# Compressed-attention masks cut to a round's blocks, with a new order of transfers and loads around the first rounds

## The edit

- The mask of the blocks seen takes 17 rows in place of 64, the same for all rounds: 16 rows for the blocks inside the span and one for all later ones. The compressed keys `A_Kc` get a copy for each span T, with the pattern of rows that belongs to it. The mask is loaded once per buffer, not in each round.
- The memory key moves from the last to the first column. Block scores, compressed maxima, selection, the rows of the bias that are sent, and the rows of the selected maxima's matmul cover only `blocks_of(r)` blocks: 16, 32, 48 or 64.
- The bias is made by one VectorE operation; GpSimd's addition is gone.
- Block scores come ahead of the compressed maxima in the plan. In the first rounds the plan puts window maxima and half of the selected maxima ahead of both, and the first scores ahead of all of them.
- The window keys of round 0 and one mask are requested by ACT. Two of the four query writes move from the end of the projection into attention. SyncE no longer waits there for the compressed values: the matmuls that read them do.
- The raw ternary weights, `w_out` and the second half of the keys are requested in round 1, other weights in round 3, in place of round 0 and the head.
- Some tiles of the projection share memory, and GpSimd clears the rows of `A_Q` that the shorter bias does not write.

```diff
-def load_seen(eng, I, A, r):
-
-    T, _ = round_of(r)
-    eng.dma_start(A["Qc"][r % NBC][R_BLK:R_MAX].rearrange("r u g t -> r (u g) t"),
-                  I["qc_rows"].bitcast(BF16)[:, SPAN * T:SPAN * T + SPAN].unsqueeze(1)
-                  .broadcast_to([NBLK, SLOTS * GA, SPAN])).then_inc(A["s_lc"][r % NBC], 16)
+def seen_rows(eng, I, Qc, sem):
+
+    eng.dma_start(Qc[R_BLK:C_MAX].rearrange("r u g t -> r (u g) t"), I["qc_rows"].bitcast(BF16).unsqueeze(1)
+                  .broadcast_to([C_MAX - R_BLK, SLOTS * GA, SPAN])).then_inc(sem, 16)
...
-                write_queries(0)
+                sp.wait_ge(pool.sem, pool.at(0, "rl0"))
+                write_queries(sp, S, A, 0)
                 sp.wait_ge(A["s_kd"], 32)
                 load_keys(sp, S, A, 0)
                 sp.wait_ge(A["s_qd"][0], 32)
                 load_compressed(sp, S, A, 0)
                 load_queries(sp, S, A, 0, 0)
                 load_queries(sp, S, A, 0, 1)
-                write_queries(1)
+                sp.wait_ge(pool.sem, pool.at(0, "rl1"))
+                write_queries(sp, S, A, 1)
 
                 sp.wait_ge(dve.sem, dve.at(0, "cklo"))
                 for row, part in enumerate(K_PARTS):
-                    sp.dma_start(A["Kc"][DA * row:DA * row + DA], cks[:, part]).then_inc(A["s_cmp"], 16)
-                write_queries(2)
-                write_queries(3)
+                    sp.dma_start(A["Kc"][DA * row:DA * row + DA].rearrange("r T u n -> r T (u n)"),
+                                 cks[:, part].rearrange("p h n -> p (h n)").unsqueeze(1)
+                                 .broadcast_to([DA, QT // 2, COLS])).then_inc(A["s_cmp"], 16)
                 sp.wait_ge(s_vs, 32)
-                sp.wait_ge(A["s_cmp"], 16 * 6)
-                sp.wait_ge(A["s_vc"], 16 * 2)
-                sp.wait_ge(A["s_qd"][1], 32)
...
                 po.wait_ge(dve.sem, dve.at(0, "cva"))
-                po.wait_ge(s_w["mem"], 16)
                 for hp in range(2):
-                    nc.gpsimd.dma_start(A["Vc"][NBLK * hp:NBLK * hp + NBLK, hp, :, 0:DA], cv[:]).then_inc(A["s_vc"], 16)
+                    nc.gpsimd.dma_start(A["Vc"][NBLK * hp + 1:NBLK * hp + NBLK, hp, :, 0:DA], cv[:]).then_inc(A["s_vc"], 16)
...
-SEL_STEPS = (["mem", "imax", "chi", "clo", "esum", "thr"] + [f"top{t}" for t in range(8)] + ["above", "kept", "sought"]
+SEL_STEPS = (["mem", "imax", "esum", "thr"] + [f"top{t}" for t in range(8)] + ["chi", "clo", "above", "kept", "sought"]
              + [f"rep{t}" for t in range(8)] + ["sel"])
...
+def blocks_of(r):
+
+    return SPAN // BLK * (r // 2 + 1)
...
-    comps = [(1.25, "comp", w, 0), (1.25, "comp", w, 1), (1.5, "imp", w, 0)] if w < ROUNDS else []
+    cost = 0.2 + blocks_of(w) / 64
+    comps = [(cost, "imp", w, 0), (cost, "comp", w, 0), (cost, "comp", w, 1)] if w < ROUNDS else []
     fine = [(0.15 + n * ng * P * (t + 1) / 960.0, "fine", v, i)
             for i, (u, t, g, ng, n) in enumerate(fine_items(v // 2))] if v < ROUNDS else []
+    half = len(fine) // 2
     if r <= 0:
-        return wins[:2] + comps + wins[2:] + fine
-    half = len(fine) // 2
+        return wins + fine[:half] + comps + fine[half:]
...
-    first = [(1.25, "comp", 0, 0), (1.25, "comp", 0, 1), (1.5, "imp", 0, 0)]
+    first = [(1, "imp", 0, 0), (1, "comp", 0, 0), (1, "comp", 0, 1)]
...
-        lo = STEP_AT[SLOTS * r] - (AHEAD if r else 0)
+        lo = STEP_AT[SLOTS * r] - (AHEAD if r else -1.5)
...
-                sp.wait_ge(A["s_k"][0], 16 * 6)
-                window_key_rows(0)
-                load_window_keys(sp, A, 0)
-                load_seen(sp, I, A, 1)
+                sp.wait_ge(A["s_qd"][1], 32)
                 load_compressed(sp, S, A, 1)
                 bias_rows(0, 0)
                 bias_rows(0, 1)
                 comp_max_rows(0)
+                load_queries(sp, S, A, 1, 0)
+                load_queries(sp, S, A, 1, 1)
                 window_rows(sp, I, Q[1], s_wr)
-                load_queries(sp, S, A, 1, 0)
                 max_rows(0)
-                window_key_rows(1)
+                window_key_rows(sp, 1)
                 load_window_keys(sp, A, 1)
-                load_queries(sp, S, A, 1, 1)
+                for i in (2, 3):
+                    write_queries(sp, S, A, i)
+                sp.wait_ge(s_zr, 1)
                 bias_rows(1, 0)
                 bias_rows(1, 1)
                 comp_max_rows(1)
-                load_seen(sp, I, A, 2)
+                seen_rows(sp, I, Qc[2], s_sr[2])
                 load_compressed(sp, S, A, 2)
-                window_key_rows(2)
-                sp.wait_ge(A["s_qd"][2], 32)
-                sp.wait_ge(A["s_qd"][3], 32)
-                load_keys(sp, S, A, 1)
+                window_key_rows(sp, 2)
                 for r in range(ROUNDS):
                     n = SLOTS * r
                     if r + 2 < ROUNDS:
@@ -949,11 +957,18 @@
                             sp.wait_ge(A["s_k"][1], 16 * 6)
                         load_window_keys(sp, A, r + 2)
                     if r + 3 < ROUNDS:
-                        load_seen(sp, I, A, r + 3)
+                        if r == 0:
+                            seen_rows(sp, I, Qc[3], s_sr[3])
+                        if r == 1:
+                            sp.wait_ge(A["s_qd"][2], 32)
+                            sp.wait_ge(A["s_qd"][3], 32)
                         load_compressed(sp, S, A, r + 3)
-                    if r == 0:
+                    if r == 1:
                         ternary.load(sp, I)
-                        load_weights(sp, G, I)
+                        load_weights(sp, G, I, 0)
+                        load_keys(sp, S, A, 1)
+                    if r == 3:
+                        load_weights(sp, G, I, 1)
                     if r + 2 < ROUNDS:
 
                         sp.wait_ge(s_pv, STEP_AT[n + 2])
@@ -967,7 +982,8 @@
                         sp.wait_ge(s_pv, STEP_AT[n + 4])
                         load_queries(sp, S, A, r + 2, 1)
                         bias_rows(r + 2, 1)
-                sp.wait_ge(G["s_w"], 16 * WEIGHTS)
+                for part, n in enumerate(WEIGHTS):
+                    sp.wait_ge(G["s_w"][part], 16 * n)
...
-                    _, u0 = round_of(r)
+                    (T, u0), nb = round_of(r), blocks_of(r)
                     for u in (2 * c, 2 * c + 1):
                         for g in range(GA):
                             for t in range(2):
                                 col = ((u % 2 * GA + g) * 2 + t) * NBLK
-                                last = add(out[:, col:col + NBLK], Qc[r % NBC][0:R_MAX, u, g, P * t:P * t + P],
-                                           Kc[0:R_MAX, u0 + u, :], col % GRP == 0)
+                                last = add(out[:, col:col + nb], Qc[r % NBC][0:C_MAX, u, g, P * t:P * t + P],
+                                           Kc[0:C_MAX, T, u0 + u, 0:nb], col % GRP == 0)
                     last.then_inc(s_df, 1)
...
+                sc.wait_ge(A["s_k"][0], 16 * 6)
+                window_key_rows(sc, 0)
+                load_window_keys(sc, A, 0)
+                seen_rows(sc, I, Qc[1], s_sr[1])
...
-                                                  src.rearrange("p (x n) -> p x n", n=NBLK), AX)
+                                                  src.rearrange("p (x n) -> p x n", n=NBLK)[:, :, 0:blocks_of(r)], AX)
...
-                        wait(ve, s_bias, w)
-                        op = nc.vector.tensor_scalar(selb[:], rep[:], 0.0, -NEG, ALU.is_lt, ALU.mult)
+                        if w:
+                            ve.wait_ge(s_st, a_at["turn bias", w - 1, 0])
+                        T, _ = round_of(w)
+                        own = ownb[:, 2 * T:2 * T + 2].rearrange("p t n -> p (t n)").unsqueeze(1).broadcast_to([P, SLOTS, 2 * NBLK])
+                        op = nc.vector.scalar_tensor_tensor(out=bias[:].rearrange("p (u t) n -> p u (t n)", u=SLOTS),
+                                                            in0=rep[:].rearrange("p (u t) n -> p u (t n)", u=SLOTS), scalar=0.0,
+                                                            in1=own, op0=ALU.is_ge, op1=ALU.mult)
...
-                def select(r):
-
-                    po.wait_ge(sel.sem, sel.at(r, "sel"))
-                    if r:
-
-                        po.wait_ge(s_st, a_at["turn bias", r - 1, 0])
-                    T, _ = round_of(r)
-                    own = ownb[:, 2 * T:2 * T + 2].rearrange("p t n -> p (t n)").unsqueeze(1).broadcast_to([P, SLOTS, 2 * NBLK])
-                    nc.gpsimd.tensor_tensor(bias[:].rearrange("p (u t) n -> p u (t n)", u=SLOTS),
-                                            selb[:].rearrange("p (u t) n -> p u (t n)", u=SLOTS), own, ALU.add).then_inc(s_bias, 1)
...
-    seen = (np.arange(NBLK)[:, None] == NBLK - 1) | (BLK * (np.arange(NBLK)[:, None] + 1) - 1 < n[None, :])
+    i, b = np.arange(BLK), np.arange(NBLK) - 1
+    seen = BLK * (np.arange(BLK + 1)[:, None] + 1) - 1 < np.arange(SPAN)[None, :]
```

(127 more changed lines are left out.)

29 lines of the change are left out of this document (10 added, 19 removed).

## The program it belongs to

```python
csim = jnp.einsum('bhgnd,bhjd->bhgnj', q, ck) * SCALE           # ck: one memory key, then 64 compressed blocks
cmask = ck_last[None, :] < jnp.arange(n)[:, None]               # a block is seen once it has ended
csim = jnp.where(cmask, csim, NEG)
c_out = jnp.einsum('bhgnj,bhjd->bhgnd', jax.nn.softmax(csim, -1), cv)
imp = jax.nn.softmax(concat(-1000, csim[..., 1:].mean(axis=2)), -1)[..., 1:]
sel_vals, sel_idx = jax.lax.top_k(imp, 8)                       # 8 blocks, and the query's own block
f_out = attention over the blocks selected, masked by sel_vals > 1e-10
s_out = attention over a window of 64 tokens
out = gates[0] * c_out + gates[1] * f_out + gates[2] * s_out
```

## The kernel as it stood

| | us |
|---|---|
| median of 3 runs | 832.69 (831.27 to 835.74) |
| the profiled execution | 834.82 |
| its span, slowest core | 833.1 |

### One profiled run, no edit

The page is one execution under the profiler, slowest core; times in us unless marked ns, Lnnn a source line. Parts: engine busy times, 40 slices in busy tenths (PEclk is TensorE's granted clock), DMA queues, the critical chain, the costliest instruction groups (busy, mean ns, idle before and its releaser), DMA issues. The chain is left out here.

```text
span 833.1 us, 19417 instructions; the slowest of 8 cores (824.9 to 833.1 us)
## 1 busy us (share of the span) xinstructions
PE 637.3 (76%) x6432; PEld 358.7 (43%) x6432; DVE 477.3 (57%) x933; ACT 377.1 (45%) x712; POOL 158.5 (19%) x413
## 2 busy tenths in 40 slices
PE   2962534487679989999899998895634789998767
PEld 2532423354445645556444443452522354453246
DVE  3574843577767588866988772100272877773042
ACT  1232002263365455654666677765132046666611
POOL 0053001222334322332223212323000000000000
PEclk9985556887899999999999999998777789999979
DMA  7588448415252232520220100001902201100000
GB/s 175 128 164 189 104 72 155 118 24 85 36 81 45 30 63 37 89 35 3 46 35 7 30 2 4 2 2 16 173 1 83 62 13 37 53 2 2 1 0 26
DMA packets 54258, 46.45 MB, mean 56 GB/s; under 512 B 11919, under 2 KB 49431, under 8 KB 53523
## 3 DMA queue, kind: packets, MB, share of 16 engines
q1 hardware_dynamic: 54099, 45.18, 27.5%
q0 software_dynamic: 64, 0.03, 0.0%
HBM read 32.86 MB, written 5.77 MB: 46 GB/s over the span
## 5 line engine op out<-in xcount | busy, mean ns | idle before, releaser
L1195 ACT ACTIVATE A_probs<-A_psum 128x512 f32<-128x512 f32 x384 | 215.0, 598 | 151.9 <-PE A_psum L985 149.4
L1282 DVE TENSOR_REDUCE A_max<-A_psum 128x1 f32<-128x768 f32 (+6 forms) x172 | 175.7, 1043 | 46.8 <-PE A_psum L985 46.3
L985 PE MATMUL A_psum<-A_Q,A_K 114*128 114x512 bf16 x288 | 100.0, 387 | 10.8 <-ACT A_probs L1195 9.4
L985 PE MATMUL A_psum<-A_K,A_Q 112*128 112x512 bf16 (+3 forms) x384 | 96.2, 343 | 14.5 <-DVE A_max L1282 11.6
L2486 DVE TENSOR_REDUCE B_max<-B_psum 128x1 f32<-128x512 f32 x128 | 81.0, 684 | 22.6 <-PE B_psum L2334 21.8
L2468 ACT ACTIVATE B_probs<-B_psum 128x512 f32<-128x512 f32 x128 | 72.0, 596 | 43.8 <-PE B_psum L2334 43.3
L985 PE MATMUL A_psum<-A_probs,Vf 128*32 128x256 f32 (+1 forms) x1280 | 79.9, 367 | 2.8 <-ACT A_probs L1195 1.2
L1433 POOL TENSOR_SCALAR_AFFINE_SELECT A_probs<-A_probs 128x256 f32<-128x256 f32 (+1 forms) x96 | 47.6, 498 | 148.3 <-ACT A_probs L1195 125.8
L1269 DVE TENSOR_REDUCE A_max<-A_psum 128x8 f32<-128x1024 f32 x32 | 38.7, 1222 | 34.6 <-PE A_psum L985 33.8
L2334 PE MATMUL B_psum<-B_Kb,B_Q 128*128 128x512 bf16 (+3 forms) x128 | 45.9, 358 | 14.3 <-PEq L1979 11.0
L985 PEld LDWEIGHTS A_psum<-A_K,A_Q 112*128 112x128 bf16 x384 | 30.5, 101 | 51.7 <-issue 40.5
(11 more groups left out here) (293 smaller groups left out, 1002.7 us busy)
## 6 DMA issues: line engine op xcount, KB each, us to landing
A_Qc<-in_qc_rows SPq DMA_DIRECT2D x8, 512.0 KB
A_Q<-A_biasT SPq DMA_DIRECT2D x32, 128.0 KB, 4.7
qd<-p_split SPq DMA_DIRECT2D x8, 384.0 KB, 5.6
A_Q<-qd SPq DMA_DIRECT2D x16, 192.0 KB
B_Dk<-in_b_dk SPq DMA_DIRECT2D x8, 384.0 KB
A_Q<-qd SPq DMA_DIRECT2D x16, 128.0 KB
A_Qc<-qd SPq DMA_DIRECT2D x8, 192.0 KB
A_KW<-A_K SPq DMA_DIRECT2D x12, 120.0 KB, 4.8
```

The source lines that it names most:

```text
L985: return nc.tensor.matmul(out, stationary, moving, start=start, stop=True, skip_group_check=True)
L1195: nc.scalar.activation(probs[:, e % NP, :], src, ACT.Exp, scale=SCALE_A).then_inc(s_ar, 1)
L1282: op = nc.vector.reduce_max(dst, src, AX)
```

## Timing with the edit

New time over old: 1.0161, so slower.

The changed kernel is slower: the ratio of its time to the kernel before is 1.0161, 95% interval 1.0113 to 1.0209, which on 833 us is +13.4 us (+9 to +17). The median of its four executions, 851.83 us, also holds disturbed ones, which the ratio leaves out; the profiled execution took 847.03 us. The forecast was 825 us, 809 to 841.

A forecast was written before the change was run, and what follows sets the result against it. The prediction took TensorE to be fed too slowly between 60 and 220 us and nearly full after that. From 832.7 us it took off 29 us of gains and added 21 us for a pause, giving 825 us, range 809 to 841.

The forecast's parts named there:

- 29 us of gains: TensorE's waits between 60 and 220 us, plus about 3 us from DVE in later rounds: together 29 us earlier.
- 21 us of a pause: Round 1: ScalarE stands about 23 us for ternary weights; 4 us covers existing waits, leaving 19, plus 2 for clock.
- less in SyncE's queue: Round 2's compressed queries: less queued on SyncE and maxima placed later remove about 7 of 10.7 us waiting.
- an earlier start: Ahead of attention: two query writes and the wait for the compressed values removed, about 4 us.
- GpSimd's bias: In the head, one hop in a chain of selections removed: about 3 us of TensorE's 13.2 us wait.
- shorter selections and maxima: In the head, scores ahead of compressed maxima, and selection and maxima reading 16 of 64 columns: about 7 us.
- window keys: In the head, TensorE's 6.3 us wait for window keys, covered by scores placed ahead: about 5 us gained.
- compressed queries: TensorE's 10.7 us wait for round 2's compressed queries, mostly removed: about 7 us gained.
- a lower clock behind the pause: Behind ScalarE's pause for the ternary weights, a lower clock adds 2 us.
- the rounds behind the head: Rounds after the head: DVE's shorter reductions give about 3 us.
- strongest way to slower: Head gains overlap, only 15 us arrive, pause costs full 25 us: 843 us; slower by over 0.5% had chance 0.25.

## Afterwards

### Why the prediction was wrong

The prediction was faster, 825 us, from 29 us of gains and 21 us of a pause; the kernel became 1.6% slower, about +13 us. The main cause of the slower kernel is the pause together with a cost that the prediction put at nothing: transfers of 17 and 19 rows. With only the request for the ternary weights put back to round 0 the ratio to the kernel before fell from 1.016 to 0.993; with only the odd transfers cut into 16 rows and the rest, to 1.001; with both, to 0.979. The miss of 21 us is made of these transfers, 10 to 14 us, and of a head whose gain was forecast 12 us too large, less 3 to 4 us by which the pause was priced too high.

- **The pause of ScalarE: right, priced a few us too high.** The step was that the ternary weights are now asked for in round 1, behind the compressed queries, while ScalarE reads them at an unchanged place; it was priced at a stand of 23 us, and 21 us net. The trace has the request at 191.2 us, forecast 194.0, and ScalarE idle for 17.0 us, TensorE for 16.1. The stand was shorter because the request came 2.8 us earlier than forecast and the transfers landed in 6.0 and 7.4 us, not in the 10.2 and 14.0 us they took in round 0. From 186 to 199 us, in which TensorE was busy for 0.08 us, the granted clock was 0.57 of full speed, nearer the lower of its two levels (1.2 GHz), and from 199 to 220 it was 0.66; the kernel before has 0.88 and 0.74 in these stretches. Net, the pause costs 13 to 19 us in the kernel with the odd transfers (median spans 839.7 and 826.3, ratios 1.0161 and 0.9929) and 17 to 18 us without them (1.0006 against 0.9794, median spans 829.3 and 812.1).
- **The transfers of 17 and 19 rows: the step that is missing.** The prediction counted the smaller mask only as less in SyncE's queue, which it is by bytes: 136 KB where there were 512 KB. From 36 to 42 us the changed kernel's DMA share is 0.07 at 24 GB/s, about one engine of 16, where the kernel before has 0.77 at 174 GB/s; the request behind the two odd transfers took 10.40 us to issue, and those behind a later mask 11.57 us. What SyncE asks for behind that is late, from the write of the keys (51.15 us for 40.87) to the compressed keys, whose landing started attention at 79.2 us in place of 75.0 on the median core. With the rows cut, the same bytes went at 160 GB/s with a share of 0.99, the issues took 0.68 and 1.29 us, attention started at 74.1 us, and the time fell by 10 to 13 us, or with the weights asked for in round 0 by 11 to 14 (0.9929 to 0.9794, median spans 826.3 to 812.1). The Trainium skill, "DMA: Bandwidth & Descriptors", section "Why a DMA increments its semaphore by 16 and not by 1", says that a transfer is spread over the largest number of engines, 16 at most, that divides the slowest dimension of both sides. By that rule 17 or 19 rows go to one engine, and the trace agrees: the DMA share of 0.07 is close to one sixteenth.
- **The gain of the head, 29 us: too large.** With both faults repaired the kernel is 17 us faster than before (0.9794, 0.9758 to 0.983). The prediction had 14 us ahead of the first scores (4 for an earlier start, 3 for GpSimd's bias, 7 for shorter selections and maxima); the median core shows 8.9 us (122.3 to 113.4). The earlier start, 4 us in the sum, didn't come: 74.93 us for 74.95 on core 3, 74.2 for 75.0 on the median core. The selection did get shorter, its bias is ready at 86.0 us in place of 90.5, but the local keys, asked for by ScalarE while SyncE asks for compressed queries, land only at 86.9 us where TensorE had used them from 81.7. For the waits between the first scores and round 1 the prediction took 12 us (5 for window keys, 7 for compressed queries). On core 3 the 10.7 us for compressed queries did go and the 6.3 us for window keys fell to 3.7, yet on the median core only 4.7 us came (13.6 at ScalarE's reading of the weights, less 8.9). TensorE's own work took up over half of the difference: its busy time in that stretch is 40.4 us where it was 36.1, for about as many matmuls, at a granted clock of 0.64 where it was 0.71. The prediction had a lower clock behind the pause and none here. That the clock is what made the busy time longer was read from the traces and not tested. The wait for the first local keys was moved rather than taken away, 9.3 us for them ahead of the scores, and waits for queries, 12.2 us in two, stay. For the rounds behind the head it had 3 us; 3.6 came (649.5 to 645.9).
- **Not a cause.** The four copies of the compressed keys, 32 KB transfers in place of 8 KB: written once, with the rest copied later, the ratio was 0.98 against 0.979, and attention started 0.8 us earlier. Whether ScalarE or SyncE asks for the first local keys moves the first scores by 2.6 us and the time by nothing that shows (0.9785 against 0.9794).
- **The way to the other side was named in half.** The prediction's strongest way to slower was half the gain of the head and the full pause, 843 us. Half of the head's gain is indeed what there was to have: 13.6 of 26 us at ScalarE's reading of the weights with both faults repaired. But in the kernel as it was changed the odd transfers took nearly all of that too: with only the weights asked for in round 0, ScalarE reads them 1.9 us earlier than before (179.8 to 177.9), and cutting the rows as well brings the other 11.7.

Two things stay open. What holds the start of attention at 74 to 75 us was not tried. The trace of core 3 names a candidate that the change left in place: GpSimd's two writes of the compressed values, issued by 69.75 us before and by 69.97 with both repairs, behind the same work on them, and then 4.6 us of idle GpSimd until the new block begins (3.6 to 6.4 us over the cores of both kernels). Before:

```profile
68.16 1.59 POOL L639 DMA_DIRECT2D A_Vc<-c_cv  x2
...
74.36 0.32 POOL L1410 MEMSET Vf<- 128x256 f32 x1 [4.61 <-POOLq L295]
```

With both repairs:

```profile
67.99 1.98 POOL L645 DMA_DIRECT2D A_Vc<-c_cv  x2
...
74.53 1.80 POOL L1443 MEMSET A_Q<- 64x2048 f32 x1 [4.57 <-POOLq L307]
```

SyncE's last request ahead of the start, issued by 70.1 us with both repairs, is as late. And what takes up the 2.6 us by which SyncE's asking for the first local keys brings the first scores forward was read from the traces only: the stretch behind the scores is longer by about as much (54.6 us for 53.0 as medians), its waits by 1.1 us and TensorE's busy time by 0.6, each little beside the spread of the cores.

### What to carry to other kernels

When a diff changes the row count of a transfer, look at the count before the bytes: 17 and 19 rows went through one DMA engine and held up the queue behind them for ten microseconds, and cutting off what was over 16 cured it. When a request is moved later in a program-ordered queue, find the place where its data are read and check that it moved too; here the request and its reader's place in the plan stood some 170 lines apart in the source, and the pause could be read from the trace before a run. Sum gains along a chain only up to the next wait that the change doesn't touch: of 29 us added up wait by wait, 17 arrived once the faults were repaired.

### What the runs showed that was not expected

- A request's issue time need not be its own cost: the 256 KB transfer of key rows that took 10.40 us to issue took 0.68 us when the two transfers ahead of it, 76 and 136 KB, were cut into 16 rows and the rest. Each long issue that was repaired here pointed at what stood in the queue ahead of it.
- The one busy engine moved 24 GB/s, so the 212 KB ahead take an estimated 9 us (212 / 24), which is about the length of the long issue.
- The ternary weights landed in 6.0 and 7.4 us when asked for at 191 us, and in 10.2 and 14.0 us when asked for at 139 us in the kernel before.
- A wait taken away from TensorE can come back as longer busy time: behind the first scores its waits fell from 25.6 to 19.0 us (medians of the eight cores, the wait just ahead of the scores counted in), and its busy time rose from 36.1 to 40.4 us at a granted clock of 0.64 for 0.71.
